# Layer 0's rotary projection: the swapped copy made by a shuffle on VectorE in place of a second matmul

### Which function is being tuned?

```python
def _rope(x, sin, cos):
    xe = x[..., ::2]
    xo = x[..., 1::2]
    re = xe * c - xo * s
    ro = xe * s + xo * c
    return jnp.stack((re, ro), axis=-1).reshape(x.shape)

def _attn(xq, ctx, wq, wkv, wo, bo):
    q = _heads(xq @ wq)
    k, v = jnp.split(ctx @ wkv, 2, axis=-1)
    ...
    q = _rope(q, sq, cq)
    k = _rope(k, sk, ck)
    sim = jnp.einsum('bhnd,bhmd->bhnm', q, k) * DH ** (-0.5)
    a = jax.nn.softmax(sim, axis=-1)
```

### Which lines change?

The second product of each rotated half is left out: one projection now makes both halves (p = 0 and 1) of a group in one pair of banks. VectorE multiplies each half by cosine and sine, reading the product twice; a new step, `swap`, exchanges neighbouring partitions of the sine product with a shuffle within each 32 partitions; GpSimd adds as before. The sine row of the table is negated once at the start, and the loads of the swapped weights are gone.

```diff
--- before.py
+++ after.py
@@ -206,17 +206,19 @@
             st.fill, st.hi, st.p, st.cross_k = fill, hi, None, cross_k
             st.part, st.unit, st.source, st.weights, st.hold = part, unit, source, weights, hold
         return [lo]
+    fill = pl.add("project", "pe", key, 2 * mms, [source, *weights, *hold], banks=2, G=G, a=a, s=s)
+    fill.p, fill.cross_k, fill.part, fill.source, fill.weights = None, cross_k, part, source, weights
     for p in range(2):
         key += 0.05 * p
         r = pl.turn("rope", len(pl.rope_free))
-        fill = pl.add("project", "pe", key, 2 * mms, [source, *weights, *hold], banks=2, G=G, a=a, s=s)
-        rot = pl.add("rotate", "dve", key + 0.01, 70 + 2 * n * 1.05, [fill, pl.rope_free[r]], G=G, a=a, s=s)
-        add = pl.add("rope_add", "pool", key + 0.02, 60 + n * 2.3, [rot], G=G, a=a, s=s)
+        rot = pl.add("rotate", "dve", key + 0.01, 70 + 2 * n * 1.04, [fill, pl.rope_free[r]], G=G, a=a, s=s)
+        swap = pl.add("swap", "dve", key + 0.015, 110 + n * 1.04, [rot], G=G, a=a, s=s)
+        add = pl.add("rope_add", "pool", key + 0.02, 60 + n * 2.3, [swap], G=G, a=a, s=s)
         hi = pl.add("hi", "act", key + 0.03, 70 + n * 0.95, [add, *hold], G=G, a=a, s=s)
         lo = pl.add("lo", "dve", key + 0.04, 70 + n * 1.15, [hi, add], G=G, a=a, s=s)
-        rot.frees = [fill]
-        for st in (fill, rot, add, hi, lo):
-            st.fill, st.rot, st.add, st.hi, st.p, st.cross_k, st.r = fill, rot, add, hi, p, cross_k, r
+        rot.frees = [fill] if p else []
+        for st in (rot, swap, add, hi, lo):
+            st.fill, st.rot, st.swap, st.add, st.hi, st.p, st.cross_k, st.r = fill, rot, swap, add, hi, p, cross_k, r
             st.part, st.unit, st.source, st.weights = part, unit, source, weights
             st.hold = hold
         rot.hold = pl.rope_free[r]
@@ -409,7 +411,7 @@
     G.low = split(pl, tp, a, s, "q", source, weights, G=G, unit=G.unit, hold=hold)
     if not a.cross:
         G.low = G.low + split(pl, tp + 0.3 * lead, a, s, "k", source, weights, G=G, unit=G.unit, hold=hold)
-        G.project_k = pl.steps[-3] if not a.rope else pl.steps[-5]
+        G.project_k = G.low[-1].fill
     else:
         G.low = G.low + ck
 
@@ -824,7 +826,8 @@
     return top
 
 
-LOAD_PARTS = {"w0self": 10, "w0cross": 10, "w2self": 9, "w2cross": 9, "l3q": 1, "l3r": 19, "l2ff": 1, "region": 19,
+PAIR_SWAP = [i ^ 1 for i in range(32)]
+LOAD_PARTS = {"w0self": 9, "w0cross": 9, "w2self": 9, "w2cross": 9, "l3q": 1, "l3r": 19, "l2ff": 1, "region": 19,
               "l1w": 1, "x0": 1, "x1": 1, "x2": 1, "x3": 1}
 
 
@@ -982,14 +985,9 @@
                                      dsel[32 * i:32 * i + 16, 32 * i:32 * i + 16]).then_inc(const_loaded, 16)
                 sp.dma_start(rope_table[:].rearrange("p k c -> p (k c)"),
                              kept_in[:, KEPT_AT["rope_c"][0]:KEPT_AT["rope_c"][0] + 2 * N]).then_inc(const_loaded, 16)
-                first = WIDE_AT["qs"][0]
                 sp.dma_start(wide_self[:, 0:3072], self0_in[:, 0:3072]).then_inc(sems["w0self"], 16)
-                sp.dma_start(wide_self[:, first:first + 2048], self0_in[:, first:first + 2048])\
-                    .then_inc(sems["w0self"], 16)
                 load_out_weights(sp, wide_self, self0_in, sems["w0self"])
                 sp.dma_start(wide_cross[:, 0:3072], cross0_in[:, 0:3072]).then_inc(sems["w0cross"], 16)
-                sp.dma_start(wide_cross[:, first:first + 2048], cross0_in[:, first:first + 2048])\
-                    .then_inc(sems["w0cross"], 16)
                 load_out_weights(sp, wide_cross, cross0_in, sems["w0cross"])
                 sp.dma_start(region[:, 0:2 * FF], kept_in[:, KEPT_AT["L0ff1"][0]:KEPT_AT["L0ff1"][0] + 2 * FF])\
                     .then_inc(sems["region"], 16)
@@ -1012,12 +1010,15 @@
                 nc.gpsimd.memset(one_mask[:], 0.0).then_inc(setup_pool, 1)
                 nc.gpsimd.memset(parts[:], 0.0).then_inc(setup_pool, 1)
 
-                pool.wait_ge(setup_pool, 3)
+                pool.wait_ge(const_loaded, 20 * 16)
+                nc.gpsimd.tensor_scalar(rope_table[:, 1, :], rope_table[:, 1, :], -1.0, None,
+                                        ALU.mult).then_inc(setup_pool, 1)
+                pool.wait_ge(setup_pool, 4)
                 for j in range(2):
                     for p in range(2):
                         first = 64 * j + 32 * p
                         nc.gpsimd.memset(one_mask[first:first + 2, p, :], 1.0).then_inc(setup_pool, 1)
-                pool.wait_ge(setup_pool, 7)
+                pool.wait_ge(setup_pool, 8)
 
             @block.vector
             def _(dve):
@@ -1212,17 +1213,15 @@
                                 pe.wait_ge(*done(x))
                         src = source(st)
                         if a.wide:
-                            for b in range(2):
-                                p = b if st.p is None else st.p
-                                name = st.part + ("s" if a.rope and b else "")
+                            for p in range(2):
                                 if st.cross_k is None:
-                                    last = nc.tensor.matmul(banks[:, st.bank + b, :],
-                                                            wide(a, name, (2 * G.g + p) * P), src,
+                                    last = nc.tensor.matmul(banks[:, st.bank + p, :],
+                                                            wide(a, st.part, (2 * G.g + p) * P), src,
                                                             start=True, stop=True)
                                     continue
                                 for g in range(GROUPS):
-                                    last = nc.tensor.matmul(banks[:, st.bank + b, g * NC:(g + 1) * NC],
-                                                            wide(a, name, (2 * g + p) * P), src,
+                                    last = nc.tensor.matmul(banks[:, st.bank + p, g * NC:(g + 1) * NC],
+                                                            wide(a, st.part, (2 * g + p) * P), src,
                                                             start=True, stop=True)
                         else:
                             name = "pick_qk" if a.name == "L1s" else f"{a.name}_{st.part}"
@@ -1521,14 +1520,22 @@
                             dve.wait_ge(*done(st.fill))
                         if fresh("dve", st.hold):
                             dve.wait_ge(*done(st.hold))
+                        filled = bank(st.fill) if st.p == 0 else banks[:, st.fill.bank + 1, :]
                         if st.cross_k is None:
-                            last = nc.vector.tensor_tensor(rope_buf[:, st.r, :, :], unit(st.fill), rope_table[:], ALU.mult)
+                            last = nc.vector.tensor_tensor(rope_buf[:, st.r, :, :],
+                                                           filled.unsqueeze(1).broadcast_to([P, 2, N]),
+                                                           rope_table[:], ALU.mult)
                         else:
-                            def by_group(ap):
-                                return ap[:, :, 0:4 * NC].rearrange("p b (g k) -> p b g k", k=NC)
-                            table = rope_table[:, :, 0:NC].unsqueeze(2).broadcast_to([P, 2, GROUPS, NC])
-                            last = nc.vector.tensor_tensor(by_group(rope_buf[:, st.r, :, :]), by_group(unit(st.fill)),
-                                                           table, ALU.mult)
+                            src = filled[:, 0:4 * NC].rearrange("p (g k) -> p g k", k=NC)
+                            to = rope_buf[:, st.r, :, 0:4 * NC].rearrange("p b (g k) -> p b g k", k=NC)
+                            last = nc.vector.tensor_tensor(
+                                to, src.unsqueeze(1).broadcast_to([P, 2, GROUPS, NC]),
+                                rope_table[:, :, 0:NC].unsqueeze(2).broadcast_to([P, 2, GROUPS, NC]), ALU.mult)
+                    elif kind == "swap":
+                        if fresh("dve", st.rot):
+                            dve.wait_ge(*done(st.rot))
+                        n = N if st.cross_k is None else 4 * NC
+                        last = nc.vector.stream_shuffle(rope_buf[:, st.r, 1, 0:n], rope_buf[:, st.r, 1, 0:n], PAIR_SWAP)
                     elif kind == "lo":
                         if fresh("dve", st.hi):
                             dve.wait_ge(*done(st.hi))
@@ -1653,8 +1660,8 @@
                 for st in order["pool"]:
                     a, G, kind = st.a, st.G, st.kind
                     if kind == "rope_add":
-                        if fresh("pool", st.rot):
-                            pool.wait_ge(*done(st.rot))
+                        if fresh("pool", st.swap):
+                            pool.wait_ge(*done(st.swap))
                         n = N if st.cross_k is None else 4 * NC
                         last = nc.gpsimd.tensor_tensor(rope_buf[:, st.r, 0, 0:n], rope_buf[:, st.r, 0, 0:n],
```

### What does the profiler show before the change?

One profiled execution on the slowest core, in us unless ns is written; L12 is line 12 of the kernel. 1 busy time (PEld: TensorE's weight loads), 2 busy tenths in 40 slices (PEclk: granted clock), 3 DMA queues, 4 the chain that ended last, 5 costly groups with the idle time before them and its releaser, 6 DMA issues.

```text
span 2305.3 us, 34646 instructions
## 1 busy us (share of the span) xinstructions
PE 2181.2 (95%) x14538; PEld 813.7 (35%) x14538; DVE 1348.5 (58%) x1715; ACT 1240.0 (54%) x1588; POOL 642.5 (28%) x364
## 2 busy tenths in 40 slices
PE   4999999999999999898999999999999999889897
PEld 3333333334444432222333333333344442222232
DVE  1866656654655567787555445444434446788762
ACT  1434434444455557677774444444455555677785
POOL 0455665556512100000002444444530000000010
PEclk9999999999999999899999999999999998999999
DMA  7000000000100020000000000000000000000000
GB/s 226 1 1 1 1 1 1 1 1 1 38 1 1 1 49 5 1 1 1 19 1 15 1 1 1 1 1 1 1 1 1 1 1 1 1 1 1 1 5 14
DMA packets 17291, 23.26 MB, mean 10 GB/s; under 512 B 8496, under 2 KB 14064, under 8 KB 16112
## 3 DMA queue, kind: packets, MB, share of 16 engines
q1 hardware_dynamic: 17136, 21.05, 3.2%
HBM read 20.00 MB, written 1.05 MB: 9 GB/s over the span
## 4 chain that ended last, share of the span: by engine, by line
PE 83%; DVE 7%; ACT 6%; issue 2%; POOL 0%; DVEq 0%; ACTq 0%; POOLq 0%
PE banks L1315 13%; PE banks L1292 12%; PE banks L1219 11%; PE banks L1274 10%; PE banks L1323 5%; PE banks L1345 5%; DVE neg_max L1579 4%; PE banks L1363 4%; ACT probs L1478 3%; PE banks L1230 3%; PE banks L1298 3%; PE banks L1332 3%; PE banks L1254 3%; PE banks L1370 2%; PE banks L1200 2%; PE banks L1205 2%
## 5 line engine op out<-in xcount | busy, mean ns | idle before, releaser
L1579 DVE TENSOR_REDUCE neg_max<-banks 128x2 f32<-128x1024 f32 (+1 forms) x640 | 712.3, 1135 | 368.4 <-PE banks L1274 366.4
L1478 ACT ACTIVATE probs<-banks 128x1024 f32<-128x1024 f32 (+1 forms) x640 | 641.9, 1024 | 413.8 <-PE banks L1298 327.1
L1669 POOL TENSOR_TENSOR probs<-probs 128x1024 f32<-128x1024 f32 x192 | 456.9, 2406 | 286.7 <-PE banks L1315 212.0
L1292 PE MATMUL banks<-qk 64*128 64x512 bf16 (+1 forms) x2048 | 304.7, 384 | 22.3 <-DVE neg_max L1579 10.4
L1274 PE MATMUL banks<-qk 64*128 64x512 bf16 (+1 forms) x2048 | 297.7, 382 | 26.1 <-DVE neg_max L1579 16.3
L1315 PE MATMUL banks<-probs,vs 128*32 128x512 f32 x2048 | 245.7, 597 | 0.3 <-ACT probs L1478 0.3
L1659 POOL TENSOR_TENSOR rope_buf<-rope_buf 128x512 f32<-128x512 f32 (+1 forms) x104 | 132.6, 1276 | 384.9 <-DVE rope_buf L1525 369.1
L1673 POOL TENSOR_TENSOR heads_out<-heads_out,recip 128x512 f32<-128x512 f32 x32 | 40.5, 1267 | 714.8 <-ACT recip L1496 714.8
L1292 PEld LDWEIGHTS banks<-qk 64*128 64x128 bf16 (+1 forms) x2048 | 86.7, 93 | 296.4 <-issue 112.7
L1219 PE MATMUL banks<-hs,wide_self 128*128 128x512 f32 x384 | 180.4, 604 | 2.1 <-ACT hs L1408 1.6
L1274 PEld LDWEIGHTS banks<-qk 64*128 64x128 bf16 (+1 forms) x2048 | 92.2, 94 | 240.5 <-issue 59.8
(11 more groups left out here) (154 smaller groups left out, 2479.8 us busy)
## 6 DMA issues: line engine op xcount, KB each, us to landing
wide_self<-self_in SPq DMA_DIRECT2D x2, 1536.0 KB, 7.6
wide_cross<-cross_in SPq DMA_DIRECT2D x2, 1536.0 KB, 9.7
region<-kept_in SPq DMA_DIRECT2D x3, 768.0 KB, 4.4
probs<-mod_w_in SPq DMA_DIRECT2D x1, 1600.0 KB, 6.3
xs<-x_in SPq DMA_DIRECT2D x4, 256.0 KB, 7.4
wide_self<-self_in SPq DMA_DIRECT2D x1, 1024.0 KB, 11.1
wide_self<-self_in SPq DMA_DIRECT2D x16, 64.0 KB, 8.6
wide_cross<-cross_in SPq DMA_DIRECT2D x1, 1024.0 KB, 13.8
```

The costliest lines, as they stand in the source:

```text
L1292: last = nc.tensor.matmul(banks[0:nk, st.bank + j, :], k_side(G, st.p, kl)[rows, lo:lo + nk], q_side(G, st.p, ql)[rows, :], start=n == 0, ...
L1478: last = nc.scalar.activation(probs[0:a.nk, st.slot, :, :], banks[0:a.nk, st.fill.bank:st.fill.bank + 2, :], ACT.Exp, scale=a.scale)
L1579: last = nc.vector.tensor_reduce(to, src, AXIS_X, ALU.max, negate=True)
L1669: last = nc.gpsimd.tensor_tensor(so_far, so_far, probs[:, G.probs[st.p, st.t].slot, :, :], ALU.add)
```

### What were the times without the change?

| what | value |
|---|---|
| time, median of three runs | 2309.8 us |
| time of the profiled execution | 2307.06 us |
| its span | 2305.3 us |
| TensorE (PE) matmul busy | 2181.2 us, 95% |
| VectorE (DVE) busy | 1348.5 us, 58% |
| ScalarE (ACT) busy | 1240.0 us, 54% |
| GpSimd (POOL) busy | 642.5 us, 28% |
| share of TensorE in the chain that ended last | 83% |
| granted TensorE clock, mean | 0.982 |

### What was expected?

TensorE was taken to bound layer 0's two attention stages, busy 99.86 of 100 us. From 2309.8 us, 87 us of removed matmuls came off and 3 us for late reductions went on, giving 2226 us, range 2204 to 2254.

### What happened to the run time?

New time over old: 0.9746, so faster.

The changed kernel takes 2246.2 us, the median of four runs (2244.04 to 2247.55), against 2306.24 us before in the same comparison: a ratio of 0.9746 with a 95% interval of 0.971 to 0.9782. It is 60 us faster. The prediction was 2226 us with a range of 2204 to 2254, so the time lies in the range, 20 us above the likeliest case.

The account below looks back on a forecast made before the run.

Parts of the forecast that it names:

- the likeliest case: Whole kernel: 2226 us, the single time predicted, inside a range of 2204 to 2254.
- the same mechanism: Layer 0 attention: TensorE bounds the stages, so dropping every second matmul of the rotated projections saves 87 us.
- mostly hidden: Layer 0: 104 added VectorE swaps hide below TensorE, rotations being made well ahead; 3 us given back for late reductions.
- removed work: Layer 0 projections: dropped matmuls save 55 us in self stage, 27.5 for cross queries, about 4 for cross keys; together 87.
- the 84 forecast: Whole kernel: the net gain forecast, 87 us of removed TensorE work less 3 us given back for late reductions.
- the sum: Whole kernel: 2309.8 us before, less 87 for removed matmuls, plus 3 for late reductions, giving 2226 us.
- a matmul taken out is time taken out: Layer 0 attention: waits run between matmul groups with hardly a gap; each old fill costs at least 1.72 us.
- The fear in the prediction: Layer 0: each of 104 swaps delays a reduction TensorE needs, about 114 us, ending at 2337; slower by over 1%: 0.04.

### Why was the prediction right, and where it was off?

The main cause of the 60 us is the TensorE work that went away in a stage that TensorE bounds. With each projection made twice, so that this work was back and nothing else changed, the kernel took 2324.3 us against 2246.2 us: 78 us. The prediction had said 87 us from the same mechanism, at 0.43 us for each removed instruction. The direction, the mechanism and the range held.

The step that failed is the price of what was added: the prediction called the swaps on VectorE mostly hidden, at 3 us, as VectorE stayed below TensorE by its busy share and the rotations were made well ahead of use, and for the second it had no row. With the removed work put back, only the rest of the change is left, and the kernel took 2324.3 us against 2306.2 us before: 18 us more, although 4 us are won by an earlier start, so some 22 us in place of 3, for the swaps and the new plan together. In the old order of the engines, also with each projection made twice, the kernel took 2321.7 us against 2305.1 before, about 20 us with the earlier start, so the new plan alone is not what costs. The removed work was over-priced too, 87 us for 78. The gain of 60 us is 24 us short of the 84 forecast; the time lies only 20 us above the likeliest case because the kernel before took 2306.2 us in this comparison and not the 2309.8 that the sum began with.

The time of a single swap was not what was mis-sized: 0.94 us were put and 0.75 us measured. With the swap cut to 32 of its 512 columns, 188 ns each, the kernel took 2238.2 us (four runs from 2228.5 to 2247.2), and eight groups in mid-stage took 239.3 us in place of 239.6 us. The shortfall is found stretch by stretch. Layer 0 is cut at the normalisations that end its 32 groups of heads, 16 in self attention and 16 in cross attention; "removed work" is the prediction's price for the instructions gone from a stretch. The last two columns, but for the loads, come from the run with each projection made twice: what the removed work was worth less than its price, and what the rest of the change cost (us):

| stretch | removed work says | measured | missing | removed work worth less | rest of the change |
|---|---|---|---|---|---|
| up to the start of layer 0 | 0 | -3.9 | -3.9 | 0 | -3.9 (loads) |
| start to the first normalisation | -12.0 | +5.5 | 17.5 | 5.3 | 12.2 |
| first to 16th | -47.9 | -35.9 | 12.0 | 3.9 | 8.1 |
| 16th to 32nd | -26.7 | -25.8 | 0.9 | -0.2 | 1.1 |

Most is missing at the beginning of the stage, and there two steps of the prediction fail: "a matmul taken out is time taken out" gave 6.7 of 12.0 us, and for what was to be "mostly hidden" 12.2 us are due, with the new plan in them. Both were read from mid-stage, where TensorE was busy for 99.86 of 100 us. At the beginning VectorE already set the pace for a while. Two stretches of the kernel before (length, PE, PEld, DVE, ACT, POOL, clock, DMA share, GB/s):

```profile
78.00:84.00 6.00, 4.06 (x30) 1.06 (x30) 6.00 (x7) 1.12 (x2) 2.49 (x2) 1.00 0.00 0
84.00:90.00 6.00, 5.35 (x18) 2.87 (x16) 6.00 (x8) 1.16 (x2) 0.00 (x0) 1.00 0.00 0
```

Four stretches of the changed kernel (same columns):

```profile
72.00:78.00 6.00, 4.06 (x18) 1.18 (x16) 5.92 (x8) 1.26 (x2) 2.16 (x2) 1.00 0.00 1
78.00:84.00 6.00, 3.97 (x18) 0.96 (x18) 6.00 (x10) 0.63 (x1) 1.98 (x2) 0.57 0.00 0
84.00:90.00 6.00, 5.01 (x26) 1.21 (x24) 5.71 (x6) 0.63 (x1) 0.90 (x1) 0.58 0.00 0
90.00:96.00 6.00, 2.09 (x18) 0.70 (x20) 6.00 (x12) 1.06 (x2) 1.27 (x1) 0.99 0.00 0
```

VectorE is busy for 23.6 of 24 us while TensorE waits in between, and the granted clock falls to 0.57 after TensorE has been idle, which means stretches at the lower of its two levels, 1.2 GHz; in the two rows of the kernel before it stayed at 1.00. From the start of layer 0 to the first normalisation TensorE is idle for 14.0 us where it was idle for 5.8. The waits that held it longest at a time between 58 and 765 us (who waited for whom: us in total, times, longest) all fall between 64 and 96 us:

```profile
PE banks L1273 <- DVE neg_max L1586: 7.4, 6, 2.0
...
PE banks L1253 <- DVE rope_buf L1525: 3.0, 1, 3.0
```

That VectorE paces a part of this stretch is shown from both sides: 10 us of extra TensorE work in the first three groups lengthened it by only 4 us (77.5 to 81.5), and swaps of 32 columns, 2.6 us of VectorE's time in place of 9.5, shortened it by 3 us (to 74.3). Neither comes through whole, so VectorE does not pace all of it. What the lower clock costs by itself is not separated from the waits, since the extra matmuls did not keep it up.

In mid-stage 12 us are missing over 15 groups. Not the swap's length holds them, as the short swap shows. From the first to the 16th normalisation TensorE is idle for 9.3 us where it was idle for 0.8, so 8.5 of the 12 us are idle time. Its waits from 150 to 500 us, all that the profile lists:

```profile
PE banks L1331 <- POOL probs L1676: 2.9, 5, 0.6
PE banks L1273 <- ACT probs L1477: 1.4, 3, 0.5
```

They are for GpSimd's running sums and for ScalarE's exponentials, while the kernel before lists no wait at all from 150 to 500 us. The other 3.5 us are time in which TensorE counts as busy. The new order changes the array between full, row and column tiles more often: 13.25 times a group where it was 11.5, counted in the traces over eight groups. The Trainium skill says on its page "TensorEngine Tiling (Array Packing)", in "Key Properties", that changing the tiling mode drains TensorE. No run here isolates that, and the number of changes alone does not explain the 3.5 us: in the old order of the engines, with 11.5 changes a group, the same TensorE work kept it busy for 237.2 us in eight groups, against 235.7 us in the changed kernel. What holds them stays open.

The fear in the prediction, that each swap holds up a reduction that TensorE waits for, did not come true in the kernel as it was changed, and came true in part in another order. With the same arithmetic in the order and the bank use of the kernel before, the swap right behind its rotation, the kernel took 2289.7 us: a gain of 15 us where 60 were had. TensorE was idle for 6 to 7% in two stretches of 100 us in mid-stage and waited mostly for VectorE. So 44 of the 60 us hang on the plan that was made anew for the changed work, with one projection for both halves and the swap as a step of its own. Which of these counts, the order, the shared projection or the swap's place, was not tried apart. With each projection made twice the two plans lie 3 us apart (2324.3 us in the new order, 2321.7 in the old), so the plan mattered only where TensorE had less to do. The prediction counted work and did not ask what the order would be: in the old order the time would have lain above its range, so that it fell inside was in part luck.

One gain was not foreseen at all: 2 MB less to load let layer 0 start at 45.5 us in place of 49.4. With the loads put back it started at 51.0 us, and the kernel took 2251.2 us in the one run made.

### What carries over to other kernels?

Price a removed instruction by the chain of waits in each stretch of its stage, not in the middle alone: at the beginning another engine may set the pace, and there the removed work is worth less (here 6.7 of 12 us) and added work is not hidden (here 12 us, the new plan included). When an engine's order is fixed ahead of time, work that moves between engines has to be planned anew; the same arithmetic won 15 us in the old order and 60 us in the new one. A cheap way to price removed work is to do it twice in the changed kernel with the order kept: here that gave 78 us at once, and with it the 18 us that the rest of the change costs.

### What did the hardware show?

VectorE's subtraction of two SBUF tiles, which takes the rest that bf16 leaves, grew though nothing in it changed. Its durations (ns, least, median and most), after the change and then before:

```profile
L1556 DVE TENSOR_TENSOR qk<-rope_buf,qk x48: 670/692/2837, 153.3 to 495.6; 128x512 bf16<-128x512 f32 x48
```

```profile
L1549 DVE TENSOR_TENSOR qk<-rope_buf,qk x48: 673/827/1561, 153.0 to 526.3; 128x512 bf16<-128x512 f32 x48
```

After the change half of them take 0.69 us or less and the longest four times as long. The timelines of VectorE and of GpSimd in the changed kernel show when:

```profile
310.79 0.75 DVE L1538 STREAM_SHUFFLE rope_buf<-rope_buf 128x512 f32<-128x512 f32 x1
311.42 2.35 DVE L1586 TENSOR_REDUCE neg_max<-banks 128x2 f32<-128x1024 f32 x2
313.68 3.48 DVE L1556 TENSOR_TENSOR qk<-rope_buf,qk 128x512 bf16<-128x512 f32 x2
```

```profile
309.00 2.37 POOL L1676 TENSOR_TENSOR probs<-probs 128x1024 f32<-128x1024 f32 x1 [4.78 <-PE banks L1314]
311.32 2.53 POOL L1666 TENSOR_TENSOR rope_buf<-rope_buf 128x512 f32<-128x512 f32 x2
313.79 12.53 POOL L1676 TENSOR_TENSOR probs<-probs 128x1024 f32<-128x1024 f32 x5
```

The two subtractions are one of 0.72 us and one of 2.61 us. The long one starts at 314.55 us, while the first of GpSimd's last five additions runs (313.79 to 316.61), and ends 0.55 us after it: about one subtraction's own time. The additions pay as well: the two that a subtraction runs into take 2.82 and 2.81 us, the other three 2.35. The swap at 310.79 takes its 0.75 us with GpSimd busy beside it, and the two reductions from PSUM behind it take their usual 1.2 us each. The Trainium skill says on its page "SBUF — State Buffer", in "Who interferes with whom", that a VectorE instruction with two SBUF inputs contends with a GpSimd instruction that reads SBUF, while one with at most one SBUF input, outside the modes that use both ports, does not; its "Summary: rules for kernel authors" says that the second of the two to issue fully blocks until the first finishes. The trace agrees: the second subtraction, issued behind an addition, takes 2.61 us, and the swap an unchanged 0.75 us.

A shuffle of 128x512 f32 takes 746 ns and one of 128x32 takes 188 ns, so 480 columns cost 558 ns, 1.16 ns each; by these two sizes an estimated 150 ns are a fixed part.
